# ScalarE's order in a slot: head 2's exponentials ahead of the copy of k

### What does this kernel compute?

```python
xn = layer_norm(x, norm_w, norm_b)
q = (xn @ q_w + q_b).reshape(Bx, Tx, H, -1)
k = (xn @ k_w + k_b).reshape(Bx, Tx, H, -1)
att = jnp.einsum('bnhl,bmhl->bnmh', q, k)
att = att + (1.0 - mask) * -1000000.0
att = jax.nn.softmax(att, axis=2)
v = ((xn @ v_w + v_b) * src_mask[:, :, None]).reshape(Bx, Tx, H, -1)
y = jnp.einsum('bnmh,bmhl->bnhl', att, v).reshape(Bx, Tx, Dx)
e = jax.nn.silu(emb) @ emb_w + emb_b
scale, shift = jnp.split(e[:, None, :], 2, axis=2)
h = layer_norm(y, sb_norm_w, sb_norm_b) * (1.0 + scale) + shift
h = jax.nn.silu(h) @ out_w + out_b
return x + h
```

### Which lines change?

In a slot, ScalarE runs the exponentials of head 2 directly behind those of head 1, and copies k after them; before, it copied k between the two. Nothing else is touched.

```diff
                 if within(s):
                     exponentials(s, 1)
+                    exponentials(s, 2)
                 if within(s + 1):
                     keep_k(s + 1)
-                if within(s):
-                    exponentials(s, 2)
                 if s == 2:
                     keep_w("o")
                 if within(s):
```

### What did one profiled run look like?

The page is one execution under the profiler, slowest core; times in us unless marked ns, Lnnn a source line. Parts: engine busy times, 40 slices in busy tenths (PEclk is TensorE's granted clock), DMA queues, the critical chain, the costliest instruction groups (busy, mean ns, idle before and its releaser), DMA issues.

```text
span 588.7 us, 12223 instructions
## 1 busy us (share of the span) xinstructions
PE 554.9 (94%) x4579; PEld 438.2 (74%) x4579; DVE 474.6 (81%) x1048; ACT 347.3 (59%) x1301; POOL 153.9 (26%) x147
## 2 busy tenths in 40 slices
PE   2998989899999999999999999999999999998676
PEld 2676766678787887887888887888877887887454
DVE  5676788888888888988888888988888877888694
ACT  2716576666566656766565656765665656677521
POOL 1031101113333321333333222323333212312235
PEclk9999999999999999999999999999999999999999
DMA  8740321010110211121111211121111100011113
GB/s 245 270 157 19 134 75 62 19 37 19 55 55 20 73 55 55 45 65 55 55 34 41 72 55 56 37 72 55 38 37 55 37 24 33 19 55 37 54 37 107
DMA packets 19867, 37.13 MB, mean 63 GB/s; under 512 B 2049, under 2 KB 2113, under 8 KB 19809
## 3 DMA queue, kind: packets, MB, share of 16 engines
q1 hardware_dynamic: 19696, 36.31, 18.8%
q10 hardware_dynamic: 112, 0.03, 0.0%
HBM read 27.95 MB, written 8.39 MB: 62 GB/s over the span
## 4 chain that ended last, share of the span: by engine, by line
PE 91%; DVE 3%; ACT 3%; DMA 1%; POOL 1%; issue 1%; ACTq 0%
PE bank_b L245 30%; PE bank_a L245 29%; PE bank_t L311 10%; PE score L303 6%; PE bank_y L322 5%; PE bank_t L282 3%; PE bank_y L329 2%; PE bank_y L282 2%; DMA yT<-in_mask_BxS_ff_dram 1%; ACT probs L506 1%; PE bank_a L382 1%; PE bank_t L245 1%; POOL res L620 1%; POOL zT_lo L624 1%; PE bank_y L245 0%
## 5 line engine op out<-in xcount | busy, mean ns | idle before, releaser
L506 ACT ACTIVATE probs<-score,neg_max 128x128 f32<-128x128 f32 x512 | 180.0, 377 | 8.5 <-DVE neg_max L709 8.5
L506 ACT ACTIVATION_READ_ACCUMULATOR probs<-score,neg_max 128x1 f32 x512 | 111.6, 218 | 0.0
L607 POOL TENSOR_TENSOR rstd<-var,minus_half 128x1 f32<-128x1 f32 (+1 forms) x37 | 24.7, 667 | 260.6 <-DVE var L682 207.2
L709 DVE TENSOR_REDUCE neg_max<-score 128x4 f32<-128x512 f32 x128 | 88.5, 692 | 4.4
L706 DVE TENSOR_TENSOR score<-score,mask_row 128x512 f32<-128x512 f32 x128 | 88.5, 691 | 2.0 <-PE score L303 2.0
L311 PE MATMUL bank_t<-ident,probs 128*128 128x128 f32 x512 | 79.1, 277 | 8.7 <-ACT probs L506 6.6
L311 PEld LDWEIGHTS bank_t<-ident,probs 128*128 128x128 f32 x512 | 60.1, 140 | 28.4 <-DVE probsT L714 10.4
L612 POOL TENSOR_TENSOR v<-v,mask_tab 128x512 f32<-128x512 f32 x32 | 42.1, 1315 | 124.4 <-DVE v L698 124.4
L714 DVE COPY probsT<-bank_t 128x512 f32<-128x512 f32 x64 | 44.2, 690 | 28.7 <-PE bank_t L311 28.7
L524 ACT ACTIVATE hT_hi<-late 128x512 fp32r<-128x512 f32 x30 | 19.0, 632 | 76.2 <-DVE late L753 76.2
L512 ACT ACTIVATE probsT<-bank_t 128x512 f32<-128x512 f32 x64 | 37.9, 593 | 35.6 <-PE bank_t L311 35.6
(11 more groups left out here) (151 smaller groups left out, 1147.5 us busy)
## 6 DMA issues: line engine op xcount, KB each, us to landing
z<-in_x_dram SPq DMA_DIRECT2D x32, 256.0 KB, 2.7
res<-in_x_dram SPq DMA_DIRECT2D x32, 256.0 KB, 2.9
out_dram<-res SPq DMA_DIRECT2D x32, 256.0 KB, 2.0
late<-in_L_cond_emb_w_dram SPq DMA_DIRECT2D x2, 2048.0 KB, 7.7
mask_row<-in_mask_BxS_ff_dram SPq DMA_DIRECT2D x8, 256.0 KB, 3.8
y<-in_L_cond_q_w_dram SPq DMA_DIRECT2D x4, 256.0 KB, 7.9
v<-in_L_cond_k_w_dram SPq DMA_DIRECT2D x4, 256.0 KB, 6.9
late<-in_L_cond_v_w_dram SPq DMA_DIRECT2D x4, 256.0 KB, 7.5
```

The lines of the kernel that those rows point to most:

```text
L506: last = act_fn(probs[h][:, cols], score[h][:, cols], ACT.Exp, bias=neg_max[:, s % 2, c:c + 1], accum_out=exp_sum[:, s % 2, c:c + 1])
L709: V.tensor_reduce(neg_max[:, s % 2, h * GB:(h + 1) * GB], score[h][:, :].rearrange("p (b n) -> p b n", b=GB), axis=AX_X, op=ALU.max, negat ...
```

### What were the times without the change?

| | |
|---|---|
| time, median of 3 runs | 591.12 us (590.36 to 591.72) |
| profiled execution: time, span | 590.55 us, 588.7 us |
| TensorE busy (matmul) | 554.9 us, 94% |
| VectorE busy | 474.6 us, 81% |
| ScalarE busy | 347.3 us, 59% |
| TensorE granted clock | 0.997 of full |
| TensorE busy from 200 to 300, 300 to 400, 400 to 500 us | 100.00 us each |
| TensorE idle before the transpose of probabilities (L311), released by ScalarE's exponentials (L506) | 6.6 us, 4 times, longest 1.8 |
| ScalarE idle before the copy of k (L493), released by the k projection (L245) | 54.5 us over 32 copies |

### Did it help?

The kernel needs nearly the same time, 0.46% less.

The kernel with the change takes 588.28 us (median of 6 runs, 587.32 to 589.08) against 590.74 us of the kernel before (6 runs, 590.24 to 591.72). The ratio is 0.9954, with a 95% interval of 0.994 to 0.9968. The profiled execution of the changed kernel took 588.48 us, its span is 586.7 us.

The account below looks back on a forecast made before the run. TensorE, busy 94% of the span, was taken to bound the kernel, so only its waits for ScalarE could gain. Savings of 3 x 0.98 + 0.09 = 3.0 us gave 588.1 us, 8 times in 10 between 587.2 and 589.4.

Parts of the forecast that it names:

- only where TensorE waited for exponentials: Transpose of the probabilities, slots 0, 2, 4 and 5: TensorE waits 6.6 us for ScalarE in four times, before 131 us.
- the second condition of the same transpose: Head 2's transpose, slot 2: VectorE's copy of head 1 frees the bank, giving 81.97 instead of 82.95, 0.98 us saved.
- 3 x 0.98 + 0.09: Early slots: 0.98 us saved in each of slots 0, 2 and 5, 0.09 in slot 4; sum 3.0 us.
- row statistics hold the copy back: Slot 4: VectorE's copy held until 114.51, so the transpose moves only from 115.35 to 115.26, 0.09 us.
- nothing moves in them: Full slots: head 2's exponentials end at 310.45, before k at 310.73; v projection starts only at 314.54; no gain.
- The strongest way to a slower kernel: Full slots: exponentials wait for their maximum, k's copy slips past 3.1 us of slack by 0.2 us; slower 0.03.
- price of 596 us: Kernel time if k's copy slips by 0.2 us in 25 full slots, 5 us in all.
- The sum: Whole kernel: the savings in slots 0, 2, 4 and 5 add to 3.0 us.
- forecast of 588.1 us: Whole kernel: predicted time, 8 times in 10 between 587.2 and 589.4; faster by over 0.2% 0.86.

### Why was the prediction right, and what it left out?

The kernel went from 590.74 to 588.28 us. The main cause of the gain, shown by its parts: in slots 0, 2 and 5 TensorE waited with the transpose of head 2's probabilities for exponentials that stood behind the copy of k on ScalarE. With them ahead of that copy, slots 0 to 5 take 96.74 us instead of 99.81. With the new order in slots 0, 2, 4 and 5 alone the kernel took 587.88 us against 590.37 of before, with slots 0 to 5 again at 96.74 us; with the new order everywhere else it took 590.45 us, no change.

- *Where the gain is.* The prediction looked for it only where TensorE waited for exponentials: 6.6 us in four times. That wait was replaced by one of 3.6 us for VectorE's copy, 3.0 us less.
- *What ends next.* The prediction took the second condition of the same transpose, VectorE's copy of head 1 out of the bank, as the new bound, and so did not count the whole 6.6 us. From the transpose of head 1 to that of head 2 the trace of before shows 2.42 us in each of the four slots; after, it is 1.44 us in slots 0, 2 and 5 and 2.32 in slot 4. That is 3 x 0.98 + 0.10 = 3.04 us, where 3 x 0.98 + 0.09 was forecast.
- *Slot 4.* The prediction said that row statistics hold the copy back there. With the copy put ahead of the moments in slot 4, beside the change, the transpose came 1.45 us behind that of head 1 instead of 2.32, and slot 6 started 0.88 us sooner still.
- *Full slots.* The prediction said that nothing moves in them (a full slot is one with all its projections), as head 2's exponentials fit into the wait for k. The idle time ahead of the copy of k fell from 1.69 to 0.30 us in a full slot, the v projection kept its 3.81 us behind the start of that copy, and 25 slots took 406.61 us before and after. The strongest way to a slower kernel, a copy of k so late that the v projection has to wait for it, did not occur. (Its price of 596 us also left out the 3 us that the early slots would have gained all the same.)
- *What it left out.* The sum was told as if all of it reached the end. In the profiled execution 3.18 us had been gained at the start of slot 31 (0.11 of it from an earlier start of slot 0), but the span is only 2.0 us shorter: the stretch from slot 31 to the end took 49.08 us instead of 47.90. TensorE's clock fell in two places there instead of one; the first fall cost nothing, as TensorE would else have waited for VectorE, and the second met 32 small matmuls, which took 1.97 us instead of 1.11, and eight output matmuls, 3.24 instead of 2.96. Forecast were 3.0 us, and the medians differ by 590.74 - 588.28 = 2.46 us. The difference lies in the last stretch as far as the trace shows it. The clock also varies without the change: among 17 executions of the kernel before, 6 had a mean clock below 0.997 (0.988 to 0.994), and the five slowest of the 17 are among them. The one execution with the change at 0.997 took 587.32 us, 2.97 us below the 590.29 that is the median of the 11 of before at that clock; one execution is too few to show it.
- *Luck in the time.* The forecast of 588.1 us started from 591.12, the median of three runs of the kernel before; six runs gave 590.74. So the start was 0.4 us too high and the gain of 3.0 us was 0.5 us more than the medians show. That the time came out within 0.2 us is in part luck; the place and the size of the gain in the early slots are not.

Whether the earlier arrival at the last slots makes such a fall of the clock more likely is open: 5 of 6 executions with the change had a mean clock of 0.991 or less, 4 of 6 with the four slots alone in the new order had 0.991 or less, but 4 of 6 with VectorE's copy moved as well, which arrives earliest, had 0.997. With the new order in all other slots it was 0.997 in 9 of 12. That is too few to tell.

ScalarE did nothing out of its written order: with k ahead, head 2's exponentials in slot 2 started only at 81.31 us, behind a copy of k for which ScalarE had waited 1.69 us; with the order exchanged it waited 0.29 us there. The Trainium skill, PSUM — Partial Sum Buffer, Engine vs sequencer instructions, says that ScalarE's queue is strict first-in, first-out, and the traces agree in these numbers.

### What carries over to other kernels?

On an engine that works strictly in its written order, put work whose inputs are ready ahead of work that waits for another engine; but count as gain only the places where the bounding engine waits for it, which here was 4 slots of 32. Size that gain by the condition that ends next, not by the wait that is seen: of 6.6 us of waiting, 3.0 could be had, and 0.9 more came only when VectorE's order was changed too. An engine's own idle time says little, since some 40 us of ScalarE's moved from one instruction to another, and the 28 slots in which this met no wait of TensorE gained nothing.

### What did the runs show of the hardware that was not expected?

TensorE's clock in the last 50 us is not the same from execution to execution. Counted from the start of slot 31, the last before the short end (at 540.80 us before and 537.62 after), the trace of the change shows a mean of 0.57 from 4.4 to 8.4 us, where the trace of before shows 1.00, and both show a second stretch at the lower level, 0.50 from 16.4 to 20.4 us with the change and 0.58 from 17.2 to 21.2 before. The price is seen in like pieces: four output matmuls in a row (L245 into bank_a) took 1.46 us at 544.95 and 0.93 us at 547.09, and the 32 small matmuls of probabilities with v (L322) took 1.97 us in the chain of the last slots where they took 1.11 in that of before. Only the second price was paid: the first went into a time in which TensorE had waited 1.43 us for VectorE before. So two executions can differ by what work a fall of the clock meets, and not only by how often it falls. In the two traces this moves the time by 1.18 us in a kernel of 590 us, a good third of what the change gains in its early slots, and over the five traces (before, with the change, and the three experiments) the time from the start of slot 31 to the end went from 46.76 to 49.21 us.
